# Two 128-row blocks of every second chunk multiplied as high and low short-float parts, in groups 3 to 8 of the first graph layer

## The edit

In groups 3 to 8 (chunks 36 to 107), the last two of the four blocks of each odd chunk are multiplied as short floats (float32r). GpSimd copies the gated features of those blocks once to a rounded high part and subtracts for the low part; for each odd chunk it does the same with the two blocks of the adjacency (128 partitions x 1024 elements: one copy, one subtraction), into two buffers used in turn. TensorE sums high x high, high x low and low x high, three short-float matmuls in place of one of full floats; these are 72 blocks. The parts lie in the memory of `early`, so the loads ahead for layer 1 begin at chunk 112 and not at 108, and are packed into 8 places, one at every second chunk, in place of 12.

```diff
--- before.py
+++ after.py
@@ -119,6 +119,11 @@
     assert D == P and NP * PC == NC and VU == 12 and NC * CB == NT and PU > SUPER
     EARLY = 2
     EH = 2 * EARLY
+
+    SB = CB // 2
+    SPLITS = 2
+    QX = (NG - 3) * NC
+    assert QS % 2 == 0 and NC % 2 == 0 and PC == 1
 
     with ExitStack() as ctx:
         def sb(name, shape, dt=F32):
@@ -178,7 +183,17 @@
             PX = PTL * D
             SCRATCH = 14 * PX
             scratch = sb0("scratch", [P, SCRATCH])
+            GS = NC // 2 * SB * D
+            HS = SB * PW
+            with ExitStack() as halves:
+                splits = halves.enter_context(nc.sbuf_tensor("splits", [P, 2 * GS + 2 * SPLITS * HS], F32R))
             early = sb0("early", [P, EARLY * N])
+            assert 2 * GS + 2 * SPLITS * HS <= EARLY * N
+            gated_hi = splits[:, 0:GS].rearrange("p (t d) -> p t d", d=D)
+            gated_lo = splits[:, GS:2 * GS].rearrange("p (t d) -> p t d", d=D)
+            adj_hi = [splits[:, 2 * GS + k * HS:2 * GS + (k + 1) * HS] for k in range(SPLITS)]
+            adj_lo = [splits[:, 2 * GS + (SPLITS + k) * HS:2 * GS + (SPLITS + k + 1) * HS] for k in range(SPLITS)]
+            adj_late = [ring_mem[:, (k + 1) * CHUNK - HS:(k + 1) * CHUNK] for k in range(RINGS)]
 
         x8 = [scratch[:, i * PX:(i + 1) * PX] for i in range(XB)]
         xn8 = [scratch[:, i * PX:(i + 1) * PX] for i in (4, 5)]
@@ -268,6 +283,8 @@
 
         chunk_full = [sem(f"chunk_full{s}") for s in range(RINGS)]
         chunk_summed = sem("chunk_summed")
+        gated_split = Steps(sem("gated_split"), ["hi", "lo"])
+        adj_split = Steps(sem("adj_split"), ["hi", "lo"])
         acc_copied = sem("acc_copied")
         epi_vec = Steps(sem("epi_vec"), [
             *(f"gpre{t}" for t in range(GT)), *(f"view2_{t}" for t in range(GT)),
@@ -320,6 +337,12 @@
         def start_of(e):
             return e * (NG - SUPER) * UG // (NG - 1)
 
+        def is_split(q):
+            return QS <= q < QX and q % 2 == 1
+
+        def split_nth(q):
+            return (q - QS) // 2
+
         HALVES = 2 * SLOTS1
 
         def half_at(i, h):
@@ -360,14 +383,15 @@
             load_chunk(2)
             load_piece(3)
             load_chunk(3)
-            ahead = [(s, v, w) for c in range(2) for s in range(EARLY) for v, w in LOADS[c]]
+            ahead = [(s, *LOADS[c][k:k + n]) for c in range(2) for s in range(EARLY) for k, n in ((0, 1), (1, 3))]
             for q in range(RINGS, QN):
                 if q % (SUPER * PC) == 0 and XB <= q // (SUPER * PC) + 2 < NP:
                     load_piece(q // (SUPER * PC) + 2)
                 load_chunk(q)
-                if q >= QN - 3 * NC and q % 2 == 0 and ahead:
-                    s, v, w = ahead.pop(0)
-                    load_units(s, s, v, w)
+                if q >= QX + RINGS and q % 2 == 0 and ahead:
+                    s, *units = ahead.pop(0)
+                    for v, w in units:
+                        load_units(s, s, v, w)
 
             for s in range(EARLY, SLOTS1):
                 for c in range(2):
@@ -419,6 +443,33 @@
                 for part in range(2):
                     row = 64 * c + 32 * part
                     pool.memset(pick[row:row + 1, c, :], 1.0).then_inc(ident_ready, 1)
+
+            def split_gated(m):
+
+                n = 2 * m + 1
+                here, late = slice(m * SB, (m + 1) * SB), slice((n + 1) * CB - SB, (n + 1) * CB)
+                pool.wait_ge(*piece_vec.at(n, "gated"))
+                pool.tensor_copy(gated_hi[:, here, :], gated[:, late, :]).then_inc(gated_split.sem, 1)
+                pool.wait_ge(gated_split.sem, gated_split.at(m, "hi"))
+                pool.tensor_tensor(gated_lo[:, here, :], gated[:, late, :], gated_hi[:, here, :].bitcast(F32),
+                                   ALU.subtract).then_inc(gated_split.sem, 1)
+
+            def split_adj(q):
+
+                k = split_nth(q)
+                hi, lo, late = adj_hi[k % SPLITS], adj_lo[k % SPLITS], adj_late[q % RINGS]
+                pool.wait_ge(chunk_full[q % RINGS], 16 * (q // RINGS + 1))
+                if k >= SPLITS:
+                    pool.wait_ge(chunk_summed, q - 2 * SPLITS + 1)
+                pool.tensor_copy(hi, late).then_inc(adj_split.sem, 1)
+                pool.wait_ge(adj_split.sem, adj_split.at(k, "hi"))
+                pool.tensor_tensor(lo, late, hi.bitcast(F32), ALU.subtract).then_inc(adj_split.sem, 1)
+
+            for m in range(NC // 2):
+                split_gated(m)
+            for q in range(QX):
+                if is_split(q):
+                    split_adj(q)
 
             def first_columns(n):
 
@@ -721,8 +772,20 @@
                 if part == 0 and c == 0 and g >= 3:
                     pe.wait_ge(acc_copied, g - 2)
                 for j in range(part * CB // parts, (part + 1) * CB // parts):
-                    mm = pe.matmul(acc0[g % 3], gated[:, c * CB + j, :], slot0[:, j, :],
-                                   start=c == 0 and j == 0, stop=c == NC - 1 and j == CB - 1)
+                    stop = c == NC - 1 and j == CB - 1
+                    if is_split(q) and j >= CB - SB:
+                        k, late = split_nth(q), j - (CB - SB)
+                        if late == 0:
+                            pe.wait_ge(gated_split.sem, gated_split.at(c // 2, "lo"))
+                            pe.wait_ge(adj_split.sem, adj_split.at(k, "lo"))
+                        b, cols = c // 2 * SB + late, slice(late * PW, (late + 1) * PW)
+                        hi, lo = adj_hi[k % SPLITS][:, cols], adj_lo[k % SPLITS][:, cols]
+                        pe.matmul(acc0[g % 3], gated_hi[:, b, :], hi, start=False, stop=False)
+                        pe.matmul(acc0[g % 3], gated_hi[:, b, :], lo, start=False, stop=False)
+                        mm = pe.matmul(acc0[g % 3], gated_lo[:, b, :], hi, start=False, stop=stop)
+                    else:
+                        mm = pe.matmul(acc0[g % 3], gated[:, c * CB + j, :], slot0[:, j, :],
+                                       start=c == 0 and j == 0, stop=stop)
                 if part == parts - 1:
                     mm.then_inc(chunk_summed, 1)
 
```

## The computation

```python
x_norm = _layernorm(x, g_in, b_in)
...
gate = y[:, 1]
sel_adj = adj * gate[:, None] * gate[None, :]
view1 = x_norm
view2 = sel_adj @ x_norm
fusion_gate = jax.nn.sigmoid(jnp.concatenate([view1, view2], axis=-1) @ Wg + bg)
fused = fusion_gate * (view1 @ W1 + b1) + (1.0 - fusion_gate) * (view2 @ W2 + b2)
...
H = X @ W.T + b
s = H @ a_s
r = H @ a_r
e = jax.nn.leaky_relu(A * s + A * r.T, negative_slope=ALPHA)
masked = jnp.where(A > 0, e, NEG)
att = jax.nn.softmax(masked, axis=1)
H_out = att @ H
```

## The kernel as it stood

| | |
|---|---|
| median of 3 runs | 1580.77 us (1578.54 to 1582.93) |
| profiled execution | 1585.73 us, its span 1583.9 us |
| PE busy | 1473.1 us (93%) |
| DVE busy | 1248.9 us (79%) |
| ACT busy | 951.4 us (60%) |
| POOL busy | 322.7 us (20%), no work of it between the first slice and about 650 us |
| mean granted TensorE clock | 0.986 |

### Its profile

The page is one execution under the profiler, slowest core; times in us unless marked ns, Lnnn a source line. Parts: engine busy times, 40 slices in busy tenths (PEclk is TensorE's granted clock), DMA queues, the critical chain, the costliest instruction groups (busy, mean ns, idle before and its releaser), DMA issues.

```text
span 1583.9 us, 19954 instructions
## 1 busy us (share of the span) xinstructions
PE 1473.1 (93%) x6685; PEld 1044.8 (66%) x6685; DVE 1248.9 (79%) x1829; ACT 951.4 (60%) x1009; POOL 322.7 (20%) x125
## 2 busy tenths in 40 slices
PE   5999999999999786599999999999999999999998
PEld 3555544444444343487878787888888877888887
DVE  5666454544542669999999999999999999999990
ACT  3333100000000222688989898998899899999985
POOL 0000000000000000134333343333333433333410
PEclk9999999999999999699999999999999999999999
DMA  7999888888899778144545454444454545554510
GB/s 251 305 302 299 304 310 310 306 313 304 313 339 391 277 250 296 47 163 167 169 168 179 169 184 166 166 166 166 166 168 167 177 171 179 171 175 168 172 34 11
DMA packets 113614, 338.10 MB, mean 213 GB/s; under 512 B 8864, under 2 KB 58016, under 8 KB 95136
## 3 DMA queue, kind: packets, MB, share of 16 engines
q1 hardware_dynamic: 81888, 312.36, 56.6%
q10 hardware_dynamic: 31680, 25.17, 4.8%
HBM read 321.77 MB, written 15.73 MB: 213 GB/s over the span
## 4 chain that ended last, share of the span: by engine, by line
DVE 45%; PE 25%; issue 24%; DMA 2%; ACT 2%; DVEq 1%; ACTq 0%; POOLq 0%; POOL 0%; SPq 0%
PE psum L724 19%; DVE stage L1220 9%; DVE early L1220 8%; DVE stage L1208 6%; DVE early L1208 6%; DMA scratch<-in_x_dram 2%; DVE moments L880 1%; PE psum L835 1%; DVE stage L1205 1%; DVE scratch L1068 1%; ACT scratch L489 1%; DVE early L1205 1%; DVE scratch L1025 1%; PE psum L737 1%; DVE early L1148 1%
## 5 line engine op out<-in xcount | busy, mean ns | idle before, releaser
L835 PE MATMUL psum<-probT,feats 128*128 128x256 f32 x2304 | 553.6, 383 | 32.5 <-ACT probT L614 31.9
L724 PE MATMUL psum<-ring_mem,gated 128*128 128x512 f32 x1152 | 510.9, 596 | 0.9 <-DVE gated L1015 0.9
L835 PEld LDWEIGHTS psum<-probT,feats 128*128 128x128 f32 x2304 | 416.5, 190 | 94.7 <-ACT probT L614 46.6
L724 PEld LDWEIGHTS psum<-ring_mem,gated 128*128 128x128 f32 x1152 | 217.8, 192 | 249.0 <-issue 245.7
L428 POOL TENSOR_SCALAR mask<-stage 128x1024 uint8<-128x1024 f32 x46 | 159.0, 3457 | 850.9 <-DVE maxes L1155 649.7
L614 ACT ACTIVATE probT<-psum 128x1024 f32<-128x1024 f32 x288 | 297.4, 1033 | 53.9 <-PE psum L826 53.9
L428 POOL TENSOR_SCALAR mask<-early 128x1024 uint8<-128x1024 f32 x44 | 138.2, 3141 | 215.8 <-DMA early<-in_adj_dram 165.8
L605 ACT ACTIVATE early<-early,negmax 128x3072 f32<-128x3072 f32 x48 | 137.8, 2870 | 27.4 <-DVE negmax L1233 24.5
L826 PE MATMUL psum<-ident,early 128*128 128x128 f32 x1152 | 151.3, 274 | 2.0 <-ACT early L605 1.9
L826 PE MATMUL psum<-ident,stage 128*128 128x128 f32 x1152 | 150.2, 273 | 2.4 <-ACT stage L605 2.2
L826 PEld LDWEIGHTS psum<-ident,early 128*128 128x128 f32 x1152 | 133.7, 141 | 26.0 <-issue 6.3
(11 more groups left out here) (120 smaller groups left out, 1434.5 us busy)
## 6 DMA issues: line engine op xcount, KB each, us to landing
ring_mem<-in_adj_cols_dram SPq DMA_DIRECT2D x144, 1024.0 KB, 5.9
early<-in_adj_dram SPq DMA_DIRECT2D x72, 768.0 KB, 5.6
stage<-in_adj_dram SPq DMA_DIRECT2D x72, 768.0 KB, 5.6
early<-in_adj_dram SPq DMA_DIRECT2D x72, 256.0 KB, 3.1
stage<-in_adj_dram SPq DMA_DIRECT2D x72, 256.0 KB, 3.1
scratch<-carry ACTq DMA_DIRECT2D x12, 768.0 KB, 7.8
carry<-scratch ACTq DMA_DIRECT2D x12, 512.0 KB, 8.1
scratch<-in_x_dram SPq DMA_DIRECT2D x12, 256.0 KB, 8.6
```

Of the source, the lines that this page charges most:

```text
L724: mm = pe.matmul(acc0[g % 3], gated[:, c * CB + j, :], slot0[:, j, :], start=c == 0 and j == 0, stop=c == NC - 1 and j == CB - 1)
L835: mm = pe.matmul(acc1[qs], feats[:, blk, :], probT[v % 2][:, j * 2 * P:(j + 1) * 2 * P], start=blk == 0, stop=blk == NT - 1)
```

## A guess before measuring

The prediction took TensorE to set the pace in groups 3 to 8. From 1580.8 us it took 15.5 us saved and added 3 us for late and denser loads, 1568.3 us; it predicted 1568.5 us, between 1563 and 1580 us.

## Measured

The edit cost 1.1% of the run time.

The changed kernel took 1597.98 us (median of 4 runs, 1592.61 to 1602.01), the kernel before 1580.65 us beside it. The ratio is 1.0107, with a 95% interval of 1.0073 to 1.0142. The profiled execution is the fastest of the four: 1592.61 us, span 1590.8 us against 1583.9 us before. The profiled execution of the kernel before took 1585.73 us, 5.1 us above the median, so this pair differs by only 6.9 us where the medians differ by 17.3 us.

What follows compares the result with a forecast made beforehand.

Steps and rivals of the forecast that it cites:

- The saving on TensorE: Groups 3 to 8: three short-float matmuls take 0.65 us in place of 0.86, so 72 blocks save 15.5 us.
- about 0.22 us: TensorE's short-float matmuls: the time from one to the next, from a pair spanning 0.82 us and 0.58 us for one.
- GpSimd's own time: GpSimd's copy and subtraction per odd chunk: 3.6 to 5.4 us together, against a period of 6.4 us for two chunks.
- Late loads will now and then hold TensorE: Adjacency loads landing late beside the carry's, and denser loads ahead: 3 us added to the time.
- TensorE sets the pace: Groups 3 to 8: TensorE is busy 60.00 of 60.00 us, with DMA at 0.89 and GpSimd at nothing.
- all of the saving is on the path: The whole 15.5 us shortens the kernel, since later groups and layer 1 simply start earlier.
- about 1591 us: Rival: GpSimd's split takes over 7 us, pacing chunk pairs at about 7.2 us, not 6.87; chance of slower 0.09.

## Looking back

### Why the prediction was wrong

**The main cause.** GpSimd and VectorE hold each other up. The epilogue of each finished group runs on VectorE and ends in a normalisation, `h1`, which TensorE transposes at a fixed place in its order. Many of the epilogue's instructions (a `tensor_scalar`, or an instruction with both inputs in SBUF) that start beside one of GpSimd stand until that one ends, and this made the chain up to `h1` about 28 us long in place of 21.3 us. In the kernel before there were 5.0 us between its end and the transposes, and 3.7 us with the faster sums of the change. The rest became waits of TensorE, 18.8 us in seven places up to the end of group 8, and spells at the lower clock behind four of them, another 6.8 us. With the parts made for two chunks only and TensorE's work unchanged the kernel took 1565.8 us in place of 1598.0 us: GpSimd's work costs 32 us, though no wait of an engine for its results shows. With the transposes moved two half chunks later, all work left as it is, it took 1567.1 us, 31 us less; that move gives the kernel before only 6 us (1574.2 us), which leaves 25 us for `h1` being late through GpSimd's work. With GpSimd's instructions cut into quarters, the 4-element instructions of this chain took at most 0.71 us in place of 2.23 us, and the kernel 1574.6 us.

The page SBUF — State Buffer of the Trainium skill states this in its section on who interferes with whom: VectorE and GpSimd have a pair of ports in common, it is locked for a whole instruction, and "the other fully blocks". It names as VectorE's part, among others, `tensor_scalar` in its two-port mode and instructions with both inputs in SBUF. This case's trace agrees: a `tensor_scalar` of 4 elements in each partition took 2.00 us in place of 0.17 us (which mode it ran in, the trace does not show), and a 128x512 addition with both inputs in SBUF took 2.73 us in place of 0.69 us.

**The saving on TensorE, forecast as 15.5 us: right in kind, a quarter too large.** The short-float matmuls were taken to follow each other at 0.215 us, read from 256-column matmuls. The forecast also read a pair of 512-column ones as "about 0.22 us", but its own numbers, 0.82 - 0.58, give 0.24 us. Six of them in a row, with the weight load of each, take 1.38 us, so 0.23 us each. An odd chunk saves 1.72 - 1.38 = 0.34 us and 36 chunks 12.2 us; with GpSimd's work taken away group 8 ended 12.25 us earlier than in the kernel before. The page TensorE: Matmul & The Clock Gate of the Trainium skill gives 215.7 ns from start to start for 512 columns at the higher clock, in its section on the 56 ns gap; here, with a new weight load for each, the trace has 0.23 us, and that decides.

**GpSimd's own time, forecast as 3.6 to 5.4 us for an odd chunk: just below its lower end.** The copy takes 1.04 us and the subtraction 2.37 us, 3.4 us in all. Four times the 0.74 us read for a quarter of the elements would be 2.96 us; the forecast put the subtraction at 2.6 us without showing how.

**"Late loads will now and then hold TensorE", 3 us put on the time: did not happen.** The parts of one chunk were ready at 307.30 us and used from 311.1 us on; from 180 us on TensorE has no wait for parts or chunks.

**The step that failed.** The forecast treated the new work as lying on an engine with nothing else to do, and asked only whether it would be ready in time. It passed from "TensorE sets the pace" to "all of the saving is on the path", and never asked how much room VectorE's chain had before the transposes. That wait of TensorE, put at nothing, was 18.8 us with 6.8 us of lower clock behind it, against 12.2 us saved, up to the end of group 8 alone. The forecast did have that GpSimd and VectorE slow each other down, but in one direction only: GpSimd's instructions slowed, the parts late, about 1591 us (its own numbers, 36 times 0.33 us more on 1580.8 us, give 1592.7 us). That time is near the measured one, but by luck, as the way to it is another: GpSimd kept up easily, and VectorE was the one that came late. Both numbers that were missing could be read before: the 5.0 us between `h1` and the transposes, and the compares of GpSimd in layer 1, whose duration goes from 2.77 us up to 5.99 us beside VectorE, a sign that the two exclude each other.

**What stays open.** In the pair of profiled executions the changed kernel was 7 us quicker from the end of group 8 to the end of group 11 (129.1 against 136.0 us). In the kernel before, TensorE waits 8.1 us in the epilogue of group 8, where VectorE had stood 18.4 us for a load, and 4.2 us in that of group 9; in the kernel after there is no wait in group 8 and one of 8.1 us in group 9. With the clock this accounts for the 7 us: all waits there are 12.5 us before and 8.2 us after, and the lower clock takes 6.8 and 3.4 us. The loads ahead for layer 1 lie at other places in the changed kernel, which may be the reason; that was not tried alone. So a part of what the kernel gains when GpSimd's parts are made for two chunks only (14.3 us by the medians, of which 12.2 us are the short floats) may be due to them. Why the other executions of the changed kernel took 4 to 9 us longer than the profiled one is not shown.

### What to carry to other kernels

Work that is moved to an idle GpSimd need not be free, even when it is never late: here it was paid by the chain of VectorE instructions that ran beside it, in which one of 4 elements took up to 2.23 us, nearly as much as the GpSimd subtraction (2.37 us). Before such a move, read how much room the chain has at the point where the saturated engine takes its result in fixed order. If there is little, make that place later (31 us here), or cut GpSimd's instructions short: quarters took 4.5 us for a chunk in place of 3.4 us and still gained 23 us over whole ones.

### What the runs showed of the hardware

Which instructions of VectorE stand and which do not, beside a GpSimd instruction that is running, kernel after. Two that stood:

```profile
312.29 2.67 POOL L466 TENSOR_TENSOR splits<-ring_mem,splits 128x1024 fp32r<-128x1024 f32 x1
312.79 2.73 DVE L1138 TENSOR_TENSOR scratch<-scratch 128x512 f32<-128x512 f32 x1
...
358.81 2.22 DVE L966 TENSOR_SCALAR lstat<-lstat 128x4 f32<-128x4 f32 x1
```

Those that did not: the `scalar_tensor_tensor` with one input in PSUM, which beside the subtraction that ended at 307.30 us kept its 1.12 us for four; the additions with one input in PSUM (0.56 us for 128x384, alone and in the one case beside GpSimd); and, though a `tensor_scalar` with its one input does stand, the reciprocals (0.90 us for 128x128, alone and in all 8 that started beside GpSimd, up to 0.95 us in both) and the batch-norm statistics (0.28 us, 26 started beside it).

```profile
304.91 2.39 POOL L466 TENSOR_TENSOR splits<-ring_mem,splits 128x1024 fp32r<-128x1024 f32 x1
...
305.69 1.12 DVE L1118 SCALAR_TENSOR_TENSOR scratch<-psum,gate,rows_sb 128x128 f32<-128x128 f32 x4
...
405.39 1.39 POOL L464 CAST splits<-ring_mem 128x1024 fp32r<-128x1024 f32 x1 [3.13 <-DMA ring_mem<-in_adj_cols_dram]
...
405.92 0.87 DVE L943 BATCH_NORM_STATS2 moments<-scratch 128x6 f32<-128x128 f32 x4
```

It goes both ways: this copy of GpSimd began at 405.39 us, while a 128x512 addition of VectorE ran to 405.88 us (405.19 + 0.69), and took 1.39 us where its median is 1.04 us.

A wait of TensorE can cost more than its length: four of the five waits of 3 to 4.4 us (not the one that ended at 330.9 us) were followed by a spell at the lower of its two clocks, 1.2 in place of 2.4 GHz, each worth some 1.7 us. In the stretches of 10 us that hold such a spell the granted clock is 0.83 to 0.84:

```profile
410.00:420.00 10.00, 8.06 (x26) 4.87 (x27) 1.69 (x8) 1.77 (x3) 3.38 (x2) 0.83 0.80 284
```
